# Squares of the norms on ScalarE, and one matmul fewer in the state update of a Mamba-2 block

## The edit

Three sets of squares move from VectorE (`tensor_tensor` with both operands alike) to ScalarE (`activation` with Square): those of the layer norms, of the input RMS norms and of the output RMS norms. The cast of the decay column `cdr` moves to ScalarE and from the preparation of the chunks to the place ahead of the state update. In the update, the matmul that makes a row and its eviction go; the remaining matmul takes the column, read 64 times over, as its weights.

```diff
@@ layernorm
-                P.op("DVE", lambda e, k=k, t0=t0: e.tensor_tensor(
+                P.op("ACT", lambda e, k=k, t0=t0: e.activation(
                     SQT[:, 0:512], RESID[:, k * T + t0:k * T + t0 + 512],
-                    RESID[:, k * T + t0:k * T + t0 + 512], ALU.mult),
+                    AF.Square),
                     reads=(rRQ[tp],), writes=(rSQT,), tag=tag + "sq")
@@ emit_front
-                P.op("DVE", lambda e, c1=c1, cdr=cdr: e.tensor_copy(
-                    cdr, DSTACK[96:128, c1 - 1:c1]),
-                    reads=(rDST,), writes=(rcdr,), tag="cd")
@@ the chunk, behind the groups of heads
+                P.op("ACT", lambda e, c1=c1, cdr=cdr: e.activation(
+                    cdr, DSTACK[96:128, c1 - 1:c1], AF.Copy),
+                    reads=(rDST,), writes=(rcdr,), tag="cd")
@@ the state update
                     P.op("PE", lambda e, q=q, cb_=cb_, cdr=cdr: e.matmul(
-                        cb_[0:1, 0:512], cdr,
-                        SGRP[:, q * 512:(q + 1) * 512], start=True, stop=True),
-                        reads=(rcdr, rCONST), writes=(rcb,), tag="cdrow")
-                    P.op("DVE", lambda e, cb_=cb_, cdrow=cdrow: e.tensor_copy(
-                        cdrow, cb_[0:1, 0:512]),
-                        reads=(rcb,), writes=(rcdrow,), tag="cdrowev")
-                    P.op("PE", lambda e, cb_=cb_, cdrow=cdrow: e.matmul(
-                        cb_[0:64, 0:512], ONESB[0:1, 0:64], cdrow,
+                        cb_[0:64, 0:512], cdr.broadcast_to([32, 64]),
+                        SGRP[:, q * 512:(q + 1) * 512],
                         start=True, stop=True),
-                        reads=(rcdrow, rCONST), writes=(rcb,), tag="cdrep")
+                        reads=(rcdr, rCONST), writes=(rcb,), tag="cdrep")
@@ the norm ahead of the output projection
             for d in range(16):
-                P.op("DVE", lambda e, d=d: e.tensor_tensor(
+                P.op("ACT", lambda e, d=d: e.activation(
                     SQT[:, 0:512], ARN[:, d * XW + 4:d * XW + 4 + TQ],
-                    ARN[:, d * XW + 4:d * XW + 4 + TQ], ALU.mult),
+                    AF.Square),
                     reads=(rARNl[d],), writes=(rSQT,), tag="yrsq")
```

## The program it belongs to

```python
x = L0_attn_u                                        # (8, 2048, 1024)
x = x + attn(layernorm(x))                           # two layers of the block below
x = x + ffn(layernorm(x))                            # 1024 -> 4096 -> 4096 -> 4096 -> 1024

def attn(x):                                         # NL = 2
    for i in range(NL):
        x = x + block(rmsnorm(x, norm_w[i]), ...)
    return x

def block(u, ...):                                   # DI 2048, 32 heads of 64, state 64
    zxbcdt = u @ in_w.T
    z, xBC, dt = split(zxbcdt); dt = softplus(dt + dt_bias)
    xBC = silu(conv4(xBC))
    x, Bm, Cm = split(xBC)
    y = ssd(x, dt, -exp(A_log), Bm, Cm, D)
    y = y * silu(z)
    y = y * rsqrt(mean(y * y) + EPS) * rms_w
    return y @ out_w.T

# in ssd, from chunk to chunk, for every head:
#   state = state * exp(cum[..., -1]) + states_of_this_chunk
```

## Where the time went without the edit

| | before |
|---|---|
| time, median of 2 runs | 6579.6 us (6559.83 to 6599.38) |
| the profiled execution: time, span | 6561.92 us, 6560.3 us |
| spans of the 8 cores | 6519.9 to 6560.3 us |
| mean granted TensorE clock | 0.785 to 0.788 |
| busy: PE, DVE, ACT, POOL | 68%, 31%, 13%, 8% of the span |
| chain that ended last | PE 49%, DVE 24%, DMA 14%, issue 7%, ACT 5% |

### Its profile

One profiled execution on the slowest core, in us unless ns is written; L12 is line 12 of the kernel. 1 busy time (PEld: TensorE's weight loads), 2 busy tenths in 40 slices (PEclk: granted clock), 3 DMA queues, 4 the chain that ended last, 5 costly groups with the idle time before them and its releaser, 6 DMA issues.

```text
span 6560.3 us, 57122 instructions; the slowest of 8 cores (6519.9 to 6560.3 us)
## 1 busy us (share of the span) xinstructions
PE 4442.4 (68%) x20928; PEld 2009.0 (31%) x20928; DVE 2012.5 (31%) x3545; ACT 879.6 (13%) x1415; POOL 550.0 (8%) x420
## 2 busy tenths in 40 slices
PE   1454744645646546456365413999999999999999
PEld 0131231321312312313223101444444444444444
DVE  2455264363462553643625524200000002000000
ACT  0310210211122102102111001101001020111010
POOL 0000100101001001000010000111111111111110
PEclk9965856756757657567576555999999999999999
DMA  3320703504307026034052123777777887777778
GB/s 111 31 26 10 70 1 28 52 1 44 36 4 67 10 20 60 1 34 45 1 54 26 13 56 69 74 78 77 77 77 77 93 97 74 77 77 76 76 75 113
DMA packets 1165858, 342.35 MB, mean 52 GB/s; under 512 B 1150066, under 2 KB 1150194, under 8 KB 1162514
## 3 DMA queue, kind: packets, MB, share of 16 engines
q0 software_dynamic: 1145344, 287.86, 45.9%
q1 hardware_dynamic: 20242, 50.83, 2.5%
HBM read 601.33 MB, written 25.17 MB: 95 GB/s over the span
## 4 chain that ended last, share of the span: by engine, by line
PE 49%; DVE 24%; DMA 14%; issue 7%; ACT 5%; DVEq 1%; ACTq 0%; SPq 0%; POOLq 0%; POOL 0%
PE PSB L1046 27%; PE PSB L532 5%; PE PSB L1010 4%; PE PSB L905 2%; DVE PSB L740 2%; PE PSB L1077 2%; DVE PSB L734 2%; DMA ULD<-uspill 2%; PE PSB L657 2%; ACT ESCR L743 2%; DMA WB<-w 2%; DMA WA<-outw 2%; DVE ARN L867 1%; DVE ARN L893 1%; DVE YSC L772 1%
## 5 line engine op out<-in xcount | busy, mean ns | idle before, releaser
L1046 PE MATMUL PSB<-ABUF,WH 128*128 128x512 bf16 x4096 | 884.4, 379 | 1.1 <-DMA WH<-h 1.1
L1046 PE MATMUL PSB<-RESID,WH 128*128 128x512 bf16 x4096 | 884.4, 379 | 0.0
L1085 DVE SCALAR_TENSOR_TENSOR YSC<-PSB,FSC_s,ULD 128x512 f32<-128x512 f32 x16 | 12.0, 751 | 1894.6 <-PE PSB L1077 1869.5
L1046 PEld LDWEIGHTS PSB<-ABUF,WH 128*128 128x128 bf16 x4096 | 400.7, 98 | 484.6 <-issue 1.6
L1046 PEld LDWEIGHTS PSB<-RESID,WH 128*128 128x128 bf16 x4096 | 400.8, 98 | 483.3
L788 PE MATMUL PSB<-XDT,GM 128*128 128x64 bf16 x1024 | 95.2, 233 | 573.6 <-DVE YTM L798 394.7
L389 POOL DMA_DIRECT2D WH<-h x128 | 214.5, 1676 | 1530.0 <-PE PSB L1046 1530.0
L532 PE MATMUL PSB<-NRM,WA 128*128 128x512 bf16 (+1 forms) x704 | 220.0, 462 | 82.5 <-ACT SZ L538 36.8
L1010 PE MATMUL PSB<-LN2B,WA 128*128 128x512 bf16 x1024 | 230.8, 384 | 56.3 <-DMA WA<-w 50.4
L421 PE MATMUL PSB<-SQT,ONESB 128*1 128x512 bf16 x64 | 37.4, 585 | 326.9 <-DVE SQT L414 233.1
L884 PE MATMUL PSB<-SQT,ONESB 128*1 128x512 bf16 x128 | 74.8, 585 | 270.6 <-DVE SQT L880 270.6
(11 more groups left out here) (134 smaller groups left out, 5127.3 us busy)
## 6 DMA issues: line engine op xcount, KB each, us to landing
WH<-h POOLq DMA_DIRECT2D x128, 1024.0 KB, 10.0
WC<-inw POOLq DMA_DIRECT2D x48, 512.0 KB, 8.0
WA<-inw POOLq DMA_DIRECT2D x40, 512.0 KB, 7.9
WB<-inw POOLq DMA_DIRECT2D x40, 512.0 KB, 8.1
uspill<-RESID SPq DMA_DIRECT2D x2, 8192.0 KB, 23.2
ULD<-uspill SPq DMA_DIRECT2D x64, 256.0 KB, 3.1
WA<-outw POOLq DMA_DIRECT2D x32, 512.0 KB, 6.8
WB<-outw POOLq DMA_DIRECT2D x32, 512.0 KB, 6.6
```

Of the source, the lines that this page charges most:

```text
L1046: P.op("PE", lambda e, k=k, wb=wb, pb=pb, rhs=rhs: e.matmul(pb[:, 0:512], wb[:, k * 128:(k + 1) * 128], rhs, start=(k == 0), stop=(k == N_ ...
```

## Expected

In the first 25 of 40 slices no engine is full; a chain of dependent steps between VectorE and TensorE, with one-copy buffers, sets the time. 193 + 144 + 20 - 10 = 347 us less, so about 6230 us, range 6190 to 6300.

## Measured

The edit saved 5.6% of the run time.

The change makes the kernel 5.6% faster: the ratio of the times is 0.9444, with a 95% interval of 0.9408 to 0.948. The profiled execution took 6187.11 us, against 6561.92 before. In some executions the cores of a die are granted a lower TensorE clock than the others and take longer, before and after the change alike; the ratio leaves these out, and where they touch an experiment, stretches of the same clock or the die at the higher clock are compared.

What follows compares the result with a forecast made beforehand.

Steps and rivals of the forecast that it cites:

- State update: In each of 128 rounds the repeating matmul moves up to the row matmul's start, 1.51 us less: 193 us.
- Output norm: Squares on ScalarE each follow their own gate; a quarter takes some 24 us in place of 42: 144 us less.
- The small squares: Input norms' squares, with a first square done early: 20 us less; ScalarE's diagonal matrices of layer 0: 10 us lost.
- The other end: First part at lower TensorE clock, big matmuls lose about 190 us, squares gain half: near 6490 us; within 2%: 0.03.

Runs made afterwards that it cites:

- the four kernels with one edit each: Kernel before, each with one: new state update 6355.26 us; output-norm squares on ScalarE 6486.82; row's eviction on ScalarE 6557.04; squares each behind its gate 6456.50.

## Looking back

### Why the prediction was right

**The main cause.** Two serial chains between TensorE and VectorE became shorter, by 333.6 of the 375 us between the two traces. The state update lost a matmul and an eviction that stood one behind the other in each of its 128 rounds: 192.7 us. In the output norm the squares had stood behind all gates in VectorE's order and now run beside them on ScalarE: 140.9 us. The new state update alone made the four chunks 192.4 us shorter, and these squares alone made gates and squares 141.2 us shorter; each left the other's stretch within 1.2 us.

The forecast was 347 us less, 6230 us, with a range of 6190 to 6300. The measured ratio of 0.9444 on the 6579.6 us of before is 6214 us; the profiled execution, at 6187.11 us, lies 3 us below the range. Of the 28 us between 347 and 375, the two chains took back 3, the small squares gave 12, and 19.5 lie outside the change.

**State update, right to the microsecond.** The forecast took the distance between two matmuls, 1.51 us, times 128 rounds: 193 us. Measured are 192.7. It held because nothing else of the chain ran between them, and because the matmul that stays waits for just what the removed one waited for. It doesn't read the state, but by the kernel's text it writes the PSUM bank that the addition of the round before reads; so it still starts 1.61 us after the multiply, behind that addition (in the last three of a chunk's four rounds). What a bank of its own would give was not tried. That it is the link and not VectorE's load was shown by giving the row's eviction to ScalarE: VectorE had the same 87 us less to do, and the chunks became 12.8 us shorter.

**Output norm, right.** The forecast said that a quarter's gates and squares take 24 us in place of 42, 144 us less in all, since one of the 16 tiles costs 1.43 us on the ScalarE side (square, matmul and back) and 1.39 on VectorE's (the two gate operations). The trace has 24.7 us, 1.45 and 1.38 us, and 141 us. The estimate of a square, 0.6 us, was read from another 512-wide operation of ScalarE and came out at 0.629. The Trainium skill ("ScalarE: Activation LUTs", What ACT_TABLE_LOAD costs) gives an activation with immediate scale and bias 186 ns and 0.833 ns for each element of a partition, from which an estimate for 512 elements is 613 ns; the trace has 629.

The same page of the Trainium skill (Rules for kernel authors) says to do multiplications on VectorE and not on ScalarE, as VectorE is faster per element in bf16. For one bf16 square the trace agrees: 425 ns there, 629 here. By that rule alone the move would be a loss. It is a gain because the squares' place in VectorE's order was the cost: left on VectorE but put each behind its own gate, they gave 111 of the 141 us.

**The small squares: the layer norms were left out of the sum.** This is the step that missed. The forecast gave the squares of the input norms 20 us, took 10 off for layer 0, and had no term for the squares of the two layer norms, though they move too. From the last residual addition of a quarter to VectorE's copy of the next projected dt, the seven later quarters gained 22.7 us, near the 20; in the four kernels that leave these squares on VectorE the same seven stretches stayed within 1.4 us of before. The first layer norm gained 5.6 us and the stretch of the second 5.7, which is the 11 us that the sum lacked. (The eight cores reach the end of the first layer norm up to 11 us apart before and 8 after; their means differ by 5.4.)

In the input norm the first square is now ready before the output projection ends, so its matmul follows the last projection matmul at once, and a later square with its matmul takes 1.45 us in place of 1.53. A third of the 22.7 us, 7.4, comes from one quarter, the first of layer 1: there VectorE clears the two state tiles, PREV and its bf16 copy PREVB, ahead of its squares (from 2005.92 to 2009.75 us before), and on ScalarE the squares don't stand behind that. Against this stand 12 us lost in the first quarter of layer 0 (10 were forecast), where ScalarE builds the diagonal matrices of the convolution before it comes to the squares. The timeline of ScalarE in the kernel after:

```profile
200.82 0.63 ACT L404 ACTIVATE YSC<-STAT 1x512 bf16<-1x512 f32 x1
201.36 31.47 ACT L465 ACTIVATE DIAG<-IDB,CWX 128x128 bf16<-128x128 bf16 x64
232.74 3.41 ACT L472 ACTIVATE DGBC<-IDB,CWBC 64x64 bf16<-64x64 bf16 x8
236.05 0.61 ACT L485 ACTIVATE SQT<-RESID 128x512 bf16<-128x512 f32 x1
...
248.45 0.72 ACT L400 ACTIVATE STAT<-STAT,EPSC 1x512 f32<-1x512 f32 x1 [1.61 <-DVE STAT L493]
```

The squares stand behind the diagonal matrices, where before VectorE did them meanwhile, from 225.11 to 236.44 us. The logarithm behind them starts at 248.45 us instead of 242.00, though the layer norm ahead had come 5.6 us sooner to its last exponential: 6.5 + 5.6 = 12.1 us. The net of the small terms is 22 us (22.7 + 5.6 + 5.7 - 12.1), not 10.

**The rest, not of the change.** The remaining 19.5 us lie outside the two chains and the small squares: 11.8 in the input projection and convolution, 0.8 in the output projection, 6.9 in the feed-forward part. All that went there are the 32 casts of the decay column, 0.15 us each on VectorE, for which nothing waited. The 11.8 us are no larger than the scatter: the stretch also moved by -14.1, -11.8, -1.6 and +7.3 us in the four kernels with one edit each, and in the execution before the change it takes 903.6 to 918.7 us on the eight cores, the profiled one being the longest (896.5 to 906.9 after). Why it varies wasn't tried.

**The other end didn't come.** A denser first part, the forecast said, could be granted a lower clock and lose 190 us, with the squares gaining only half. The granted clock of the two layers was 0.67 before and 0.69 after, and the squares of the output norm gained 141 of 144 us. The 190 us had no row behind them, and no run shows such a loss.

### What to carry to other kernels

Price a step of a serial chain by the distance between two starts in the timeline, with the 0.1 to 0.15 us from one engine's end to the next one's start, not by its engine's busy time: here 0.58 + 0.68 us of work were 1.51 us of chain in one place, and 0.68 us of VectorE's work moved to ScalarE, with the chain left whole, was worth 0.1. Before moving work to another engine, ask whether its place in the engine's order is what costs: work that only needs item d shouldn't stand behind the work on all items. And look at what already stands in the other engine's order, as the squares of layer 0 show.

### What the runs showed of the hardware

- A square of 128 x 512 takes 629 ns on ScalarE from bf16 and 627 from f32. On VectorE it takes 425 from bf16 and 690 from f32, so the move is slower for one kind of source and faster for the other.
- A matmul of 512 columns at the low clock takes 0.601 us with one row and 64 columns of weights, 0.608 with 32 rows and 64 columns that are one column read over and over, and 0.581 with 32 rows and one column. The weight load of the repeated column took 0.12 us in place of 0.07. Repeating the column in the weights cost next to nothing and made a second matmul needless.
- Square on ScalarE brought no table load: there are as many before and after, in the two layers 16 for the projection's Silu and 8 at each of four other places.
